# Sums over heads of an expert attention: from VectorE reductions and PE transposes to accumulated PE products with the identity

### What does this kernel compute?

```python
def _L2_ffn_ref(x, Wq, Wk, Ws, Wd, Wv, Wo):      # b=8, t=128, d=128
    H, DH, E, SEL = (8, 64, 5, 2)
    ...
    gl_v = (x @ Ws).reshape(b, t, h, e)
    wv = _topk_mask(gl_v, SEL) * jax.nn.sigmoid(gl_v)
    xv = jnp.einsum('btd,edk->btek', x, Wv)
    v = jnp.einsum('bthe,btek->bhtk', wv, xv)
    scores = jnp.einsum('bhid,bhjd->bhij', q * scale, k)
    probs = jax.nn.softmax(scores, axis=-1)
    attn = jnp.einsum('bhij,bhjd->bihd', probs, v)
    gl_o = (x @ Wd).reshape(b, t, h, e)
    mask_o = _topk_mask(gl_o, SEL)
    out = jnp.einsum('bthe,bthk,ekd->btd', mask_o, attn, Wo)
    return out
```

### Which lines change?

VectorE's two reductions a batch are gone, and with them the tiles `per_expert` and the signal `l2f_summed`. PE instead multiplies each head's weighted block (as the stationary operand) by the identity and accumulates over the 8 heads in PSUM, so that the sums come out already turned: 8 products of 128x128 for experts 0 and 1, 8 for experts 2 and 3, and 8 of 64x128 for expert 4, where three transposes stood. GpSimd writes its parts in an order in which two experts' blocks lie side by side; the products are the same in number and size. GpSimd and ScalarE now wait for PE's products where they waited for VectorE's sums. The stage has two steps fewer, and the pieces of PE and ScalarE come two steps earlier; the output product's pieces stand at other steps. The wait for `l2f_shifted` stays. All strings of TURNS are new, for the stages from the first layer on and not for this stage alone.

```diff
-    ("l2f", "dve", {"l2f_gl_kept": 2, "l2f_picked": 2, "l2f_v": 16, "l2f_shifted": 4, "l2f_shares": 4,
-                    "l2f_summed": 4}),
+    ("l2f", "dve", {"l2f_gl_kept": 2, "l2f_picked": 2, "l2f_v": 16, "l2f_shifted": 4, "l2f_shares": 4}),
...
 TURNS = {            # every string of pe, act, dve and pool is another; the first line of pe:
-            "0100000100000000000000000000000001010101000011110101010101010101010101010101010101010101101111111111"
+            "0100000100000001101010000000001101100100100000111101000111010010001001110101010111011101110000011011"
...
-            o_parts = [v_parts, room(0, 2048).rearrange("p (e h d) -> p e h d", e=4, h=WH)]
+            o_parts = [o.rearrange("p (b h k) -> p b h k", b=2, h=WH) for o in (flat_VS[:, 0:2048], room(0, 2048))]
...
-            per_expert = [small[:, 320:640], room(7040, 320)]
...
-            L2F_HALVES = 2 * GROUP + 9
+            L2F_HALVES = 2 * GROUP + 7
...
-                    g = (h - 9) // 2
+
+                    g = (h - 7) // 2
                     if h % 2 and 0 <= g < GROUP:
-                        pe.wait_ge(*at("l2f_summed", g + 1))
+                        pe.wait_ge(*at("l2f_o_parts", g + 1))
                         pe.wait_ge(*at("l2f_shifted", GROUP))
                         if g >= 2:
                             pe.wait_ge(*at("l2f_out_kept", g - 1))
-                        for b, n in ((0, 128), (1, 128), (2, 64)):
-                            m = nc.tensor.transpose(bank(g % 2)[0:n, 128 * b:128 * b + 128],
-                                                    per_expert[g % 2][:, 128 * b:128 * b + n], ident)
+                        for b in range(2):
+                            for n in range(WH):
+                                m = nc.tensor.matmul(bank(g % 2)[:, 128 * b:128 * b + 128],
+                                                     o_parts[g % 2][:, b, n], ident,
+                                                     start=n == 0, stop=n == WH - 1)
+                        pe.wait_ge(*at("l2f_expert4", GROUP + g + 1))
+                        for n in range(WH):
+                            m = nc.tensor.matmul(bank(g % 2)[0:64, 256:384], o_part4[g % 2][:, n], ident,
+                                                 start=n == 0, stop=n == WH - 1)
                         m.then_inc(sem("l2f_out_turned"), 1)
                         yield
-                    g = (h - 10) // 2
-                    if h % 2 == 0 and 0 <= g < GROUP:
+                    for g in {10: (0, 1), 12: (2,), 14: (3,)}.get(h, ()):
...
                         if g >= 2:
-                            act.wait_ge(*at("l2f_summed", g - 1))
+                            act.wait_ge(*at("l2f_out_turned", g - 1))
...
-                    g = (h - 9) // 2
+                    g = (h - 7) // 2
                     if h % 2 and 0 <= g < GROUP:
                         act.wait_ge(*at("l2f_out_turned", g + 1))
...
-                    g = (h - 7) // 2
-                    if h % 2 and 0 <= g < GROUP:
-                        dve.wait_ge(*at("l2f_o_parts", g + 1))
-                        dve.wait_ge(*at("l2f_expert4", GROUP + g + 1))
-                        if g >= 2:
-                            dve.wait_ge(*at("l2f_out_turned", g - 1))
-                        a = per_expert[g % 2].rearrange("p (e d) -> p e d", e=NE)
-                        dve_link(nc.vector.tensor_reduce(a[:, 0:4], o_parts[g % 2].rearrange("p e h d -> p e d h"),
-                                                         AX.X, ALU.add), wait=False)
-                        nc.vector.tensor_reduce(a[:, 4], o_part4[g % 2].rearrange("p h d -> p d h"), AX.X,
-                                                ALU.add).then_inc(sem("l2f_summed"), 1)
-                        yield
...
                     if g >= 2:
-                        pool.wait_ge(*at("l2f_summed", g - 1))
+                        pool.wait_ge(*at("l2f_out_turned", g - 1))
                     for e in range(4):
-                        m = nc.gpsimd.tensor_tensor(o_parts[g % 2][:, e], o_kept[g % 2], bc(o_pick[:, g, :, e], 2, WD),
-                                                    ALU.mult)
+                        part = o_parts[g % 2][:, e // 2, :, WD * (e % 2):WD * (e % 2) + WD]
+                        m = nc.gpsimd.tensor_tensor(part, o_kept[g % 2], bc(o_pick[:, g, :, e], 2, WD), ALU.mult)
...
             def l3a_pool(pool, i):
                 if i == 0:
-                    pool.wait_ge(*at("l2f_summed", GROUP))
+                    pool.wait_ge(*at("l2f_out_turned", GROUP))
                     nc.gpsimd.memset(flat_VS, 0.0).then_inc(sem("v_cleared"), 1)
```

More of the change, by code:

```diff
@@ L160 @@
-            "0101010101111100111101110110010111100001111001000000111110000110100010000000111000001111000000000011"
-            "11000111100001111111000011111111000001011101111111111111001"),
+            "0100000100000001101010000000001101100100100000111101000111010010001001110101010111011101110000011011"
+            "0111111111110100011110001000000010001110010000101000100110110101111001011011111011111110100011000010"
+            "0100000101100011111111111010100011101010001110101010011011011000101010101101111100000100000111000111"
@@ L162 @@
+            "1001110101010001001001000011111111100111101100100010010110000001100100000100110111011110100111100100"
+            "0000010000000010001100001101111110110000111010111010110110001000011000000101111000100100011010101100"
+            "1110111011111111101000011100111011011000111110000111001000000000011100011110000001101101111000001111"
+            "0000000000001011111101011001000011111111101011001101011100001101111101"),
         (
-            "001100101011000010111001000010010010010001110101010101001101010101011000110110111111101")),
+            "00110010101100001011010001000011001010110110111001100011011101000100110110010110011111")),
@@ L164 @@
     "act": (
         (
[L166 to L170, removed]
@@ L171 @@
-            "1001010001111001101011110100101011110000100000100111111111111111111100001001"),
+            "0101001000100000010100010110011010001101011101101101111011000000100001000110001000011010010110011101"
+            "0101101111111011110100010000100001010001111111111101010011010100110101001101100011010101111100010000"
+            "0000001111010111111100010100100110010000100000001000111111110011111111111101000101000110001010001000"
+            "0100101000010110101111110110110011100100000001000100110011110110111011011001010001000001001000010001"
@@ L172 @@
+            "0100101011011011111101111101001111101101000100010110000110100010100000100110101011000101111011101000"
+            "01000000000001101000111110010100000101111111001100101100111110011010011011110111"),
         (
-            "001011010010011010001000100001010101101001011001101010010101011011110111101")),
+            "001011010010010110000001100011011001111101000101110001100010110101101110101")),
     "dve": (
         (
-            "0101000000000000000001101100110101010101010101001001011101111011011101111010100000101010101011001010"
@@ L177 @@
[L177 to L180, removed]
+            "0101000000001101010001010010011001101000110101110110000101011011110111010101000110100011011101101010"
@@ L181 @@
+            "0110100110110101011001000111100000000011010001111011011010110010000100000001000011101110011111111111"
+            "1110100110010010000110101101001010010010011000001110000001010110001110101111101010101101101011001001"
+            "0001001100011001101100011000010010011001010111011001100100110000110010110001000000101010001011100111"
+            "11111100001100111110110111101"),
         (
-            "000111001011001100101010001010101010110101001101")),
+            "0001110010110011000101010101101001101011000101101")),
@@ L183 @@
     "pool": (
         (
-            "0101001100000111110000000001111111110000011111000000000000000011111000001111100001100000001100110001"
-            "1111"),
+            "0101001100000111110000111100000111110000011111000000000011111001000011001100011111100000001100011001"
+            "000000111101111111"),
         (
```

### What does the profiler show before the change?

How to read it: one execution, slowest core, us unless ns; L and a number is a source line. 1 busy time by engine, 2 the same in 40 slices (tenths; PEclk the granted TensorE clock), 3 DMA queues, 4 the chain that set the end, 5 groups by cost and what they waited for, 6 DMA issues and landing times.

```text
span 963.7 us, 15033 instructions
## 1 busy us (share of the span) xinstructions
PE 734.6 (76%) x5704; PEld 508.6 (53%) x5715; DVE 629.7 (65%) x1319; ACT 539.0 (56%) x1181; POOL 194.2 (20%) x180
## 2 busy tenths in 40 slices
PE   0999999889797688699898866677557846568951
PEld 0797656556574276357465434343336534445741
DVE  3456443312445954965756786889998999847676
ACT  1355488866795655576454466555655545335730
POOL 6002000000201011000101112434645454503000
PEclk9999799999798758699999977657567767579975
DMA  8300000000000000000000000000000000000000
GB/s 338 164 2 2 1 1 1 1 1 1 1 1 1 0 1 2 1 1 2 1 1 2 1 1 2 0 1 1 0 1 1 1 1 0 1 0 1 2 1 22
DMA packets 2071, 13.55 MB, mean 14 GB/s; under 512 B 248, under 2 KB 400, under 8 KB 1488
## 3 DMA queue, kind: packets, MB, share of 16 engines
q1 hardware_dynamic: 2000, 12.59, 3.3%
HBM read 12.06 MB, written 0.52 MB: 13 GB/s over the span
## 4 chain that ended last, share of the span: by engine, by line
PE 47%; DVE 30%; ACT 12%; issue 8%; DMA 1%; POOL 1%; SPq 0%; DVEq 0%; ACTq 0%; POOLq 0%
PE PS L494 7%; PE PS L464 4%; PE PS L521 4%; PE PS L987 4%; PE PS L973 3%; DVE mx L481 3%; PE PS L527 3%; DVE SP L2091 2%; DVE X L414 2%; ACT L1003 1%; ACT L1012 1%; DVE E L482 1%; PE PS L1486 1%; PE PS L698 1%; PE PS L1499 1%
## 5 line engine op out<-in xcount | busy, mean ns | idle before, releaser
L502 ACT ACTIVATE PT<-PS 77x512 f32<-77x512 f32 (+1 forms) x160 | 93.1, 587 | 82.2 <-PE PS L494 81.7
L494 PE MATMUL PS<-con,E 128*77 128x128 f32 (+1 forms) x608 | 107.7, 309 | 36.1 <-POOL E L1792 22.2
L494 PEld LDWEIGHTS PS<-con,E 128*77 128x77 f32 (+1 forms) x608 | 77.5, 163 | 80.1 <-issue 32.6
L481 DVE TENSOR_REDUCE mx<-PS 128x8 f32<-128x616 f32 (+1 forms) x80 | 70.4, 879 | 45.7 <-PE PS L469 15.2
L447 POOL TENSOR_TENSOR SP<-KT,con 128x308 f32<-128x308 f32 (+1 forms) x40 | 30.4, 791 | 328.5 <-ACT KT L622 179.3
L464 PE MATMUL PS<-SP,QT 32*128 32x308 f32 (+1 forms) x320 | 76.5, 568 | 21.7 <-DVE w L482 13.0
L521 PE MATMUL PS<-PT,VS 77*32 77x128 f32 (+1 forms) x1280 | 72.5, 316 | 10.2 <-DVE ONT L544 7.8
L973 PE MATMUL PS<-XT,w 128*128 128x512 f32 x128 | 66.5, 629 | 12.7 <-ACT E L1009 6.5
L952 DVE SCALAR_TENSOR_TENSOR Y<-PS,SP,Y 128x128 f32<-128x128 f32 x128 | 36.0, 345 | 48.4 <-PE PS L987 36.0
L580 ACT ACTIVATE E<-E 128x616 f32<-128x616 f32 (+1 forms) x64 | 50.7, 793 | 18.0 <-DVE E L482 16.7
L482 DVE TENSOR_TENSOR E<-PS,mx 128x616 f32<-128x616 f32 (+1 forms) x60 | 54.8, 913 | 2.1
(11 more groups left out here) (407 smaller groups left out, 1793.4 us busy)
## 6 DMA issues: line engine op xcount, KB each, us to landing
w<-w_in SPq DMA_DIRECT2D x2, 2048.0 KB, 15.9
w<-w_in SPq DMA_DIRECT2D x1, 2325.5 KB, 23.2
w<-w_in SPq DMA_DIRECT2D x1, 2003.5 KB, 27.5
con<-con_in SPq DMA_DIRECT2D x1, 1016.5 KB, 6.9
row<-row_in SPq DMA_DIRECT2D x1, 777.0 KB, 8.9
X<-x_in SPq DMA_DIRECT2D x2, 256.0 KB, 3.2
out<-X SPq DMA_DIRECT2D x2, 256.0 KB, 2.0
w<-w_in SPq DMA_DIRECT2D x1, 406.0 KB, 7.5
```

Source lines behind the costliest of these rows:

```text
L481: dve_link(nc.vector.tensor_reduce(m, s, AX.X, ALU.max))
L494: t = nc.tensor.transpose(bank(2)[0:K, j * 128:(j + 1) * 128], src[:, h * K:(h + 1) * K], ident)
L502: nc.scalar.activation(PT[0:K, m % 2, 512 * half:512 * half + 512], bank(2)[0:K], ACT.Copy).then_inc(sem("probs_kept"), 1)
```

### What were the times without the change?

| | |
|---|---|
| median of 3 runs | 961.12 us (960.57 to 963.5) |
| profiled execution, its own time | 965.51 us |
| its span | 963.7 us |
| mean granted TensorE clock | 0.83 |
| PE busy | 734.6 us (76%), 5704 instructions |
| VectorE (DVE) busy | 629.7 us (65%), 1319 instructions |
| ScalarE (ACT) busy | 539.0 us (56%) |
| GpSimd (POOL) busy | 194.2 us (20%) |
| chain that ended last | PE 47%, DVE 30%, ACT 12%, issue 8% |

### What was predicted before the run?

VectorE was taken to bound the kernel where the change acts; 16 us gained less 7 us at the trailing stream's end, some 9 us, and 2 us more for the turns gave 950 us, range 932 to 967 us.

### Did it help?

Run time went up by 2.2%.

The changed kernel took 984.48 us (median of 4 runs, 980.08 to 988.41) against 962.31 us for the kernel before: the ratio is 1.0217, with a 95% interval of 1.015 to 1.0284. A second comparison, on another occasion, gave 1.0114 (1.0015 to 1.0212). So it is slower, by one to two per cent; 950 us was forecast. Ratios here are of executions in the faster of two states that a kernel's executions fall into, while a median in us is of all of them.

What follows compares the result with a forecast made beforehand.

Steps and rivals of the forecast that it cites:

- What VectorE's removal gives: In the changed stage, the leading stream's sums, 18.7 us of VectorE, mostly come off the path: 16 us gained.
- What PE's free time holds: On PE, about half of the 56 us of added products fits into its idle time.
- The trailing stream's end: Behind the trailing stream's last scores, PE's four batches of 24 products, 32 us, end about 7 us later.
- The price of one product: On PE in the changed stage, 332 ns a product, so 56 us for 168 more.
- the higher clock that was hoped for: On PE, busier stretches may be granted a higher clock than about 0.7; no separate size given.
- The turns: The reordered turns, touching all stages, couldn't be priced and were given 2 us more gain.
- The strongest way to the other side: PE's products ahead of other stream's, clock still low: 56 us or more replace VectorE's 37, 975 us; chance of slower 0.22.

### Why was the prediction wrong?

**The main cause.** The 24 products a batch that add and turn the heads are PE's in place of VectorE's, and PE pays for them mostly at the end of the stage, where the trailing stream sets the time. The changed kernel came to 1.0217 and 1.0114 of before in two comparisons. With the same turns and one head's products in place of eight, it came to 0.997 and 0.9948. So the products cost 16 us (both kernels in one comparison) to 24 us (in different ones). What they replaced, 37.4 us of VectorE, was worth only about 4 us of the time: with neither VectorE's sums nor the further products the kernel took 0.996 of before with the old turns. The loss is the difference of the two.

**What VectorE's removal gives: wrong, and the decisive step.** The prediction took VectorE's 93.9 busy us in 100 for the bound and 16 of the leading stream's 18.7 us for a gain. All the sums taken away, in both streams, gave 0.3 to 0.5%. From the trailing stream's entry to its last scores, where the 16 us should have shown, the time fell from 65.7 to 61.7 us without the products, and to 64.9 us with them. In the kernel with one head's products and the new turns, over the 86 us of the trailing stream's stage, VectorE was busy 67.3 us, PE 63.3 us at a granted clock of 0.78, and GpSimd 63.2 us. So the others stood close behind VectorE, and the distance to them wasn't asked for. That this closeness is why so little was gained is read from the busy times and the chain; no run shows it by itself.

**What PE's free time holds: nearly right for the leading stream, wrong as to the path.** The prediction let about half of 56 us go into PE's idle time and put nothing for the leading stream's products. In the trace of the changed kernel PE is busy 94 of 100 us between 750 and 850 us, at 0.96 and 0.90 of full clock, and the products of all eight batches, 44 us, stand on the chain that ended last. But in the time the leading stream's products are nearly hidden: with them alone the kernel took 0.994 of before, and from the trailing stream's entry to its last scores it was 64.8 us, 3.1 us more than without any.

**The trailing stream's end: right in kind, mis-sized.** It was forecast that the trailing stream's products start once its last scores are shifted and make the end about 7 us later. From the last scores to the stage's end it was 29.3 us before and 41.3 us after, 12.0 us more. With the trailing stream's products alone that stretch was 39.2 us, against 24.3 and 30.0 us in two executions without products. Three sizes were off. The count began at 808.2 us, at the row of the last batch but one; the last scores were shifted at 815.5 us, and from there the forecast's own 32 us of products and 5 us of the rest end at 852.5 us against 838.5 us, 14 us late and not 7. It left out what PE does for the other stream in that stretch: the projection of the next layer at 818.45 us, 4.53 us long, behind which the first product of the trailing stream starts at 822.98 us. Against these two, the four batches of products took 22.3 us and not 32. In their place VectorE's sums of the trailing stream had stood on the chain before, with 16.9 us.

**The price of one product: too high, and for two reasons.** The forecast took 332 ns, the mean length of one instruction of the transpositions of the scores; but these follow each other sooner than they end (that row had 11.1 us busy for 56 of them, 198 ns each). The 192 products were busy 45.8 us, 239 ns each, though a product is two instructions and a transposition one. Less the 24 transpositions that they replaced, about 0.91 us for three or 7.3 us, PE got 38.5 us more and not 56. (Over the whole span its busy time rose by 24.8 us; where the rest was saved was not looked into.) The other reason is that PE got a higher clock: behind the last scores 0.95, against 0.63 before, a mix of the levels of 1.2 and 2.4 GHz. The Trainium skill, "TensorE: Matmul & The Clock Gate", Part 1, What's actually happening, says that the gate follows how busy PE has been. The two stretches agree, with 36.2 of 41.3 us busy in the first and 16.0 of 29.3 us in the second. But the clock wasn't the same in every execution of one kernel: the kernel with one head's products ran the 94 PE instructions of this stretch at 0.85 in one (busy 16.8 of 24.3 us) and at 0.61 in another (busy 23.3 of 30.0 us). The second stretch took 5.7 us longer, and its lower clock came with the larger busy share. So the higher clock that was hoped for came, it wasn't enough, and some of what the products seem to cost in a pair of traces is the clock of the execution beside them.

**The turns: 2 us better was forecast, about nothing found.** With one head's products only, old and new turns came to 0.996 and 0.997. With the products on PE and the old turns the kernel took 1.0385 of before, so with the products the new turns are 1.7 to 2.7% of the time better. With VectorE's sums put back under the new turns it took 1.0306, with PE waiting 23.3 us for sums whose place in the order was chosen by hand. The turns fit the division of work that they were made with. The leading stream's 32 us of delay at the stage's entry look large in the trace; the trailing stream, which sets the end, came 3.2 us later.

**The strongest way to the other side** named PE's products ahead of the other stream's work and 975 us. The side was the right one; the level of the clock was not the reason, as PE ran at 0.90 to 0.96 where the products stood. Its number doesn't follow from its terms either: 56 us in place of 37 us are 19 us more, 980 us and not 975.

**What stays open.** The size of the loss, between 1.1 and 2.2%, since the runs of before differed by 13 us in their medians from one comparison to another. The size of the products' price, 16 to 24 us by the ratios and 14.5 to 20.2 us by the stage in the traces. Whether the small worth of VectorE's sums would be larger with an order of turns made for a kernel without them. And whether the trailing stream's products could begin sooner: they use the banks of its scores and wait for the last of these; other banks for them were not tried.

### What carries over to other kernels?

Before work is moved off a full engine, ask how far behind it the next ones are in the same stretch; here VectorE at 94% of its time was worth 4 us of 37.4. Price the tail for itself: take the moment when the receiving engine may begin from the last of the rows that release it, and count what that engine does there for other streams. Where the order of work is fixed ahead, compare two divisions of work only with an order made for each, or with the moved work taken out altogether. And before a difference between two traces is put down to the work, look at the granted clock of the stretch in a second execution of the same kernel: here it moved a stretch by 5.7 us.

### What did the runs show of the hardware?

The 16 products of 128x128 fp32 blocks with the identity took 3.57 us, 223 ns from one to the next, and the 8 of blocks 64 wide 1.89 us, 236 ns. So here the width of the block that stands in PE didn't matter: expert 4, a fifth of the data, took a third of the products' time. The changed kernel's source view of the two lines has the same length for both:

```profile
L1913 PE MATMUL PS<-con,VS x128: 272/275/377, 760.5 to 844.1; 128*128 128x128 f32 x128
L1918 PE MATMUL PS<-con,w x128: 272/273/324, 764.2 to 853.4; 128*64 128x128 f32 x128
```

A transposition in full flow took half of that, 111 ns (four of L1874 in 0.44 us at 767.22 us of the changed kernel's chain).

What the clock does to the products can be seen inside one execution, of the kernel with the sums on PE and the turns of before. Two batches' products, in order of time:

```profile
855.69 5.37 PE PS L1916 x32
...
866.69 3.77 PE PS L1916 x32
```

And the windows inside them, the granted clock behind the POOL column:

```profile
855.70:861.00 5.30, 5.30 (x33) 5.18 (x32) 0.00 (x0) 0.60 (x1) 0.00 (x0) 0.66 0.00 0
866.70:870.40 3.70, 3.70 (x33) 3.58 (x33) 0.00 (x0) 0.00 (x0) 0.52 (x1) 1.00 0.00 0
```

The same 16 products took 5.37 us at a mean clock of 0.66 and 3.77 us at 1.00. And one kernel, the changed one with one head's products only, ran the same stretch of 94 PE instructions at 0.85 in one execution and at 0.61 in another, busy 16.8 us and 23.3 us.

VectorE's two reductions and PE's three transpositions took 4.67 and 0.91 us a batch, 5.6 us together; PE's 24 products take 5.5 us. The sum for one batch is nearly the same either way. What the change moved is the engine on which it is spent.
